# The sums of the interaction's weight pairs: made once and kept in DRAM, instead of made in each turn

## The diff under test

In turn 0 the four weight sums are made as before, and each is also stored from its buffer to a new tensor in DRAM (4 MB in all, on the queue that loads the ring). From turn 1 on VectorE makes no sums: the ring has four more units in each turn, the stored sums, each just ahead of the product that takes it, and TensorE reads them in the ring. A weight's slot is now free after its own product. The sums with n of 2 and 3 in turn 0 wait until the buffer's earlier sum has been stored.

```diff
     if inter:
-        out += [("int", 0, 0), ("int", 1, 0), ("int", 0, 1), ("int", 1, 1), ("int", 2, 0), ("int", 2, 1)]
+        sums = [[("sum", n, 0)] if i else [] for n in range(N)]
+        out += [("int", 0, 0), ("int", 1, 0), ("int", 0, 1), *sums[0], ("int", 1, 1), *sums[1], ("int", 2, 0), *sums[2],
+                ("int", 2, 1)]
     if tail:
         out += [("topz", 0, 0)]
     if inter:
-        out += [("int", 3, 0), ("int", 3, 1)]
+        out += [("int", 3, 0), *sums[3], ("int", 3, 1)]
...
+            if kind == "sum":
+                return [(S["int_c"], N * i + a + 1)]
             if kind == "int":
-                return [(S["ws_ready"], N * i + a + 1), (S["int_done"], N * i + a + 1)]
+                summed = [(S["ws_ready"], a + 1)] if i == 0 else []
+                return summed + [(S[("int_a", "int_done")[b]], N * i + a + 1)]
...
+                    if (kind, i) == ("sum", 1):
+                        sp.wait_ge(sum_stored[a % 2], 16 * (a // 2 + 1))
...
+                    src = dram["wsum"][a] if kind == "sum" else dram["wf"][unit, :, 0:size]
+                    sp.dma_start(ring_f[:, slot, 0:size], src).then_inc(ring_loaded[slot], 16)
...
+            def store_sum(n):
+                sp.wait_ge(S["ws_ready"], n + 1)
+                sp.dma_start(dram["wsum"][n], ws[n % 2][:, :]).then_inc(sum_stored[n % 2], 16)
...
             load_unit(16)
+            store_sum(0)
             store_o(NT - 1, 2)
             store_o(NT - 1, 3)
-            for k in range(17, 20):
+            load_unit(17)
+            store_sum(1)
+            for k in range(18, 20):
                 load_unit(k)
             store_o(NT - 1, 4)
             store_o(NT - 1, 5)
             load_unit(20)
+            store_sum(2)
             load_unit(21)
...
-            for k in range(22, len(BLEND)):
+            load_unit(22)
+            store_sum(3)
+            for k in range(23, len(BLEND)):
                 load_unit(k)
...
-            def weight_sum(i, n):
-                g = N * i + n
-                at = [ring_at(i, "int", n, j) for j in range(2)]
+            def weight_sum(n):
+
+                at = [ring_at(0, "int", n, j) for j in range(2)]
                 for slot, value in at:
                     dve.wait_ge(ring_loaded[slot], value)
-                if g >= 2:
-                    dve.wait_ge(S["int_c"], g - 1)
+                if n >= 2:
+                    dve.wait_ge(S["int_c"], n - 1)
+                    dve.wait_ge(sum_stored[n % 2], 16)
                 dve.tensor_tensor(ws[n % 2][:, :], ring_f[:, at[0][0], :], ring_f[:, at[1][0], :], ALU.add)\
                    .then_inc(S["ws_ready"], 1)
...
-                    weight_sum(i, 0)
+                if i == 0:
+                    weight_sum(0)
...
             def product_sums(i, n):
                 if n == 0:
                     pe.wait_ge(S["as_ready"], DT * i + 4)
-                pe.wait_ge(S["ws_ready"], N * i + n + 1)
-                w = tiles(ws[n % 2][:, :])
+                if i == 0:
+                    pe.wait_ge(S["ws_ready"], n + 1)
+                    w = tiles(ws[n % 2][:, :])
+                else:
+                    w = tiles(unit(i, "sum", n))
```

More of the change, by code:

```diff
@@ L709, in mix @@
         wo_stored = [sem(f"wo_stored{k}") for k in range(2)]
+        sum_stored = [sem(f"sum_stored{k}") for k in range(2)]
         o_stored = [sem(f"o_stored{k}") for k in range(2)]
@@ L807, in load_unit @@
                 else:
-                    unit = {"int": INT + 2 * a + b, "meas": MEAS + a, "post": POST, "topz": TOPZ, "top2": TOP2W}[kind]
+                    if (kind, i) == ("sum", 1):
+                        sp.wait_ge(sum_stored[a % 2], 16 * (a // 2 + 1))
+                    unit = {"sum": None, "int": INT + 2 * a + b, "meas": MEAS + a, "post": POST, "topz": TOPZ, "top2": TOP2W}[kind]
                     size = DT * TOP2 if kind == "top2" else UNIT
-                    sp.dma_start(ring_f[:, slot, 0:size], dram["wf"][unit, :, 0:size]).then_inc(ring_loaded[slot], 16)
+                    src = dram["wsum"][a] if kind == "sum" else dram["wf"][unit, :, 0:size]
+                    sp.dma_start(ring_f[:, slot, 0:size], src).then_inc(ring_loaded[slot], 16)
                 if (kind, a) == ("meas", 1):
@@ L1426, in _ @@
                     turned(NT - 1, 1)
-                if inter:
-                    weight_sum(i, 1)
+                if i == 0:
+                    weight_sum(1)
                 if i == 0:
@@ L1436, in _ @@
                     parts(i, 0)
-                    weight_sum(i, 2)
+                if i == 0:
+                    weight_sum(2)
                 if over:
@@ L1445, in _ @@
                     parts(i, 1)
-                    weight_sum(i, 3)
+                if i == 0:
+                    weight_sum(3)
                 if i == 0:
@@ L1802 @@
     dram["wo"] = nc.dram_tensor("wo", (2, 2, P, UNIT), F32, kind="Internal").ap()
+    dram["wsum"] = nc.dram_tensor("wsum", (N, P, UNIT), F32, kind="Internal").ap()
     dram["o"] = nc.dram_tensor("o", (NT, 2, 2, P, DT, D), F32, kind="Internal").ap()
```

## The program it belongs to

```python
attn_r = out_r @ Wo_r.T + bo_r
attn_i = out_i @ Wo_i.T + bo_i
R = jnp.einsum('bnd,ned->bne', attn_r, int_Wr) - jnp.einsum('bnd,ned->bne', attn_i, int_Wi)
I = jnp.einsum('bnd,ned->bne', attn_r, int_Wi) + jnp.einsum('bnd,ned->bne', attn_i, int_Wr)
...
phase = jnp.arctan2(Ii * Rj - Ri * Ij, Ri * Rj + Ii * Ij)
f = jnp.cos(phase) * strength[..., None]
sup_r = jnp.einsum('bijd,bjd->bd', f, R)
sup_i = jnp.einsum('bijd,bjd->bd', f, I)
```

## The kernel as it stood

| what | us |
|---|---|
| median of 3 runs | 3019.56 (3018.58 to 3019.88) |
| the profiled execution's own time | 3014.45 |
| its span in the trace | 3012.5 |
| TensorE (PE) busy | 2895.9 (96%) |
| VectorE (DVE) busy | 1841.1 (61%) |
| ScalarE (ACT) busy | 1150.5 (38%) |
| HBM traffic | 380.54 MB read, 85.99 MB written, 155 GB/s over the span |
| projections of turn 4 and of turn 5 begin, by the chain of waits | 2559.14 and 2646.74, 87.6 apart |
| weight sums (L1251), first and last start | 2271.6 and 2887.4, 32 of them, 2.28 each |

### One profiled run, no edit

The page is one execution under the profiler, slowest core; times in us unless marked ns, Lnnn a source line. Parts: engine busy times, 40 slices in busy tenths (PEclk is TensorE's granted clock), DMA queues, the critical chain, the costliest instruction groups (busy, mean ns, idle before and its releaser), DMA issues.

```text
span 3012.5 us, 33466 instructions
## 1 busy us (share of the span) xinstructions
PE 2895.9 (96%) x11760; PEld 2188.4 (73%) x11760; DVE 1841.1 (61%) x2575; ACT 1150.5 (38%) x1773; POOL 97.5 (3%) x65
## 2 busy tenths in 40 slices
PE   8999999999999999999969999999989999999985
PEld 6878878888888888878858888888876455555542
DVE  4445534355534564443425777787766998888894
ACT  4334433344323443253325555545543132233321
POOL 0000000000000000000040000000001100000000
PEclk9999999999999999999989999999999999999997
DMA  4222235522444224438881322222248656666541
GB/s 168 94 74 98 97 122 160 175 101 97 126 146 133 98 98 129 146 107 274 290 313 68 107 72 88 105 98 98 91 170 335 249 222 250 259 262 251 226 177 39
DMA packets 159025, 467.85 MB, mean 155 GB/s; under 512 B 11216, under 2 KB 76880, under 8 KB 116944
## 3 DMA queue, kind: packets, MB, share of 16 engines
q1 hardware_dynamic: 89168, 430.84, 39.5%
q10 hardware_dynamic: 68736, 35.66, 3.9%
q0 software_dynamic: 1024, 0.07, 0.0%
HBM read 380.54 MB, written 85.99 MB: 155 GB/s over the span
## 4 chain that ended last, share of the span: by engine, by line
PE 41%; ACT 4%; DVE 3%; DMA 1%; issue 1%; SPq 0%; DVEq 0%
PE bank L1566 16%; PE bank L1498 8%; PE bank L1514 6%; PE bank L1588 5%; PE bank L1527 4%; ACT k_st L908 3%; PE bank L1539 1%; PE bank L1472 1%; DMA o_sb<-wf 0%; DMA wo<-o_sb 0%; DMA ring_r<-wo 0%; ACT o_sb L950 0%; DVE pb L1368 0%; DVE work_b L1328 0%; DVE pa L1326 0%
## 5 line engine op out<-in xcount | busy, mean ns | idle before, releaser
L502 DVE TENSOR_TENSOR w_lo<-w_raw,w_hi 128x512 fp32r<-128x512 f32 x544 | 371.6, 690 | 747.3 <-ACT w_hi L365 746.4
L365 ACT CAST w_hi<-w_raw 128x512 fp32r<-128x512 f32 x544 | 331.5, 617 | 416.8 <-PE bank L644 236.8
L644 PE MATMUL bank<-x_hi,w_hi 128*128 128x512 f32 x1024 | 402.7, 393 | 14.5 <-DVE w_lo L502 14.5
L644 PE MATMUL bank<-h_hi,w_hi 128*128 128x512 f32 x1024 | 402.6, 393 | 4.3 <-ACT stage L440 3.7
L644 PE MATMUL bank<-x_hi,w_lo 128*128 128x512 f32 x1024 | 401.0, 392 | 0.0
L644 PE MATMUL bank<-x_lo,w_hi 128*128 128x512 f32 x1024 | 401.0, 392 | 0.0
L644 PE MATMUL bank<-h_lo,w_hi 128*128 128x512 f32 x1024 | 399.4, 390 | 0.0
L644 PE MATMUL bank<-h_hi,w_lo 128*128 128x512 f32 x1024 | 399.3, 390 | 0.0
L1498 PE MATMUL bank<-s_in,w_qk 128*128 128x512 f32 x1536 | 370.5, 397 | 11.7 <-POOL ident L871 11.6
L1498 PEld LDWEIGHTS bank<-s_in,w_qk 128*128 128x128 f32 x1536 | 286.9, 189 | 71.2 <-POOL ident L871 12.0
L644 PEld LDWEIGHTS bank<-x_hi,w_hi 128*128 128x128 f32 x1024 | 193.9, 189 | 56.8 <-issue 11.6
(11 more groups left out here) (157 smaller groups left out, 3529.2 us busy)
## 6 DMA issues: line engine op xcount, KB each, us to landing
ring_f<-wf SPq DMA_DIRECT2D x96, 1024.0 KB, 7.2
w_raw<-w1r SPq DMA_DIRECT2D x32, 1024.0 KB, 4.9
w_raw<-w1i SPq DMA_DIRECT2D x32, 1024.0 KB, 4.9
w_raw<-w2r SPq DMA_DIRECT2D x32, 1024.0 KB, 5.5
s<-stage ACTq DMA_DIRECT2D x128, 256.0 KB, 4.7
w_raw<-w2i SPq DMA_DIRECT2D x32, 1024.0 KB, 5.9
s_in<-s SPq DMA_DIRECT2D x32, 1024.0 KB, 7.8
o<-o_stage SPq DMA_DIRECT2D x64, 512.0 KB, 2.7
```

What stands on the lines that cost most here:

```text
L365: act.copy(w_hi[:, q, :], w_raw[:, slot, q * QC:(q + 1) * QC]).then_inc(wh_ready, 1)
L502: dve.tensor_tensor(w_lo[:, q, :], w_raw[:, slot, q * QC:(q + 1) * QC], w_hi[:, q, :], ALU.subtract).then_inc(wl_ready, 1)
L644: mm = pe.matmul(out, a_, b_, start=(kt == 0 and k == 0), stop=(kt == KT - 1 and k == 2))
```

## A guess before measuring

The prediction took TensorE to bound the kernel where the change acts; only turn 1's wait gives time back, so 3019.6 - 2.3 = 3017.3 us, with a range of 3013.5 to 3021.5.

## Measured

The kernel needs nearly the same time, 0.24% more.

| | before | after |
|---|---|---|
| median, us | 3019.09 (3016.85 to 3019.91, 12 runs) | 3025.36 (3022.67 to 3029.71, 12 runs) |
| ratio to before | | 1.0024, 95% interval 1.0015 to 1.0032 |
| span of the profiled execution | 3012.5 | 3027.9 |
| VectorE busy | 1841.1 | 1778.9 |
| HBM read, written | 380.54 MB, 85.99 MB | 409.90 MB, 90.18 MB |

The kernel became slower by 0.24%, or 6 us; 3017.3 was forecast, with 3021.5 as the upper bound. The profiled execution of before lies 4.6 us under its median (3014.45 against 3019.09) and that of after 4.4 us over its own (3029.71 against 3025.36), so the two spans differ by 15.4 us and not by 6. Of that, 6.0 us are there before the last stage begins, where the change acts on nothing: its first projection starts at 2245.30 before and 2251.31 after, and in the five experiments it starts anywhere from 2244.81 to 2249.14.

What follows compares the result with a forecast made beforehand.

Steps and rivals of the forecast that it cites:

- most of VectorE's saved time is worth nothing: Whole last stage: 28 sums of 2.28 us, 64 us, leave VectorE, but TensorE depends on nearly none of that time.
- what turn 1 gives back: Turn 1's third product: its 5.7 us wait shrinks only in part, as activation sums are still needed; 2.3 us saved.
- The slow restart: Turn 1, product after the idle time: 5.06 us against 3.60; idle time shrinks but stays, so nothing counted as gained.
- the extra loads cost nothing in the full turns: Ring in each of 7 turns: 25 units of 1 MB instead of 21, seven others ahead of each; no wait expected.
- the forecast's upper estimate: DMA share in the middle turns with the added units: roughly 0.71 x 25/21 = 0.85.
- the sums arrive 3.4 us apart: Ring in turns 1 to 7: stored sums come 3.4 us apart at products of 3.60 us.
- The strongest way to slower: Ring falls behind during the sums; 7 turns each lose 1 us waiting and 1.5 us slow restart: about 3035 us.
- turn 0's four stores ought to land before their buffers are needed again: Turn 0: the stores of the four weight sums finish before VectorE reuses their buffers; no time counted for them.

## Review

### Why the prediction was wrong

The kernel became slower, 3025.36 us against 3019.09 (ratio 1.0024), where 3017.3 and a change within 0.2% were forecast. **The main cause is the four stores of weight sums in turn 0, which stand in the one queue that also carries the attention's last pieces out and turn 1's weights in: TensorE waited 12.2 us for those weights, where it had not waited for them before.** Without the stores, and with all 28 extra loads kept, the kernel took 3014.49 us (0.9987 of before); the kernel before with nothing but the four stores added took 3024.16 us (1.0020).

- **Right: most of VectorE's saved time is worth nothing.** It lost 62.2 us of busy time, and TensorE's turns still follow at 87.6 us.
- **Right in size, with one term short: what turn 1 gives back.** The forecast was that the third product would still wait for the activation sums and would start 2.3 us earlier. Without the stores it started 104.1 us after the stage's first projection instead of 106.2, so 2.1 us earlier, and its wait was 2.5 us where the wait for the weight sum had been 5.7. The slow restart was put at nothing gained, because the idle time "shrinks and does not vanish", and that failed: after 5.67 us of idle time one product took 5.06 us instead of 3.60, with the granted clock at 0.50 in its first part, while after 2.49 us the clock stayed at 1.00 and the block of 72 matmuls (nine products' worth) took 31.17 us, 0.43 each. That is another 1.4 us, and from the stage's first projection to turn 2 the kernel without the stores took 134.7 us against 138.1. Its median is 3.6 us lower (3014.49 against 3018.07).
- **Right: the extra loads cost nothing in the full turns.** The DMA share from 2440 to 2860 us rose from 62.8% to 76.9%, under the 85% of the forecast's upper estimate, and TensorE waited for nothing there. The forecast had the sums arrive 3.4 us apart, which stands in no row: the products follow each other at 3.43 us, but in a full turn of the kernel before those that take a sum begin 6.9, 7.3 and 14.2 us apart, which leaves the ring more room. The strongest way to slower that was named, a ring that falls behind in every turn and about 3035 us, did not happen.
- **Wrong, and the step that failed: "turn 0's four stores ought to land before their buffers are needed again".** The forecast put the stores at nothing in its sum, by this one sentence without a row behind it. It did not hold. The store of sum 0 was not issued when the sum was made (2281.15) but at 2292.59, behind two other stores in the queue, and VectorE waited 7.8 us for the two buffers. And the sentence asked only who needs the buffers, not what stands behind the stores in the queue. The attention's pieces of 512 KB took up to 12.99 us to land (10.3 before), the weights for the second half of turn 1's projections (two units of 1 MB) could only be issued once all had landed, 11.2 us later than before, and the fourth store stood between them. So the second of them landed 94.0 us after the stage's first projection instead of 78.5. In the kernel before that was only about 0.4 us ahead of its use (an estimate from its issue, its 8.3 us to landing and the start of that half), and the half was ready for it only some 3 us later than before; the rest, 12.2 us, became waiting. With copies of the same size at the same places and no wait of VectorE for a sum, the wait on the ring was still 10.9 us and the kernel took 3022.69 us (1.0012): traffic in the queue is enough for most of the loss. With two of the stores moved behind those weights the wait fell to 6.9 us and the time to 3020.37 (1.0007); with 4 MB moved there and no wait of VectorE for a store it fell to 0.3, and the time to 3015.66 (0.9993).
- **The sum as it came out,** in the two traces, from the stage's first projection to turn 2's first: 12.2 of waiting and 1.4 of slow restart, 1.25 for a sum held up by its buffer's store, less 5.7 and 1.5 saved, and 1.2 more at the start of the stage (60 matmuls in 16.61 against 15.38 us, which comes before any store of a sum). That is 8.9 of the 9.7 us that the traces differ by, and the 1.2 at the start is not shown to be the stores'. It is the granted clock: TensorE had idled 8.4 us before the stage's first projection in the kernel before and 9.7 in the changed one, and over the first 8 us of the stage the clock was 0.80 on average in the one and 0.63 in the other.

The rows fit a queue that passes on in order what it was given: small stores land late when large ones are ahead, a piece in 12.99 us where the kernel's median is 2.7. The Trainium skill says of order, in "DMA: Bandwidth & Descriptors", section "Queues, rings and completion order", that each DMA engine takes a ring's descriptors in ring order. The traces agree with that rule but do not test it, because the rate was also near its top: in the crowded stretch, 2290 to 2350 us, many 1.5 us slices of the changed kernel's traffic stand at 421 to 431 GB/s and none above. The same page of the Trainium skill, section "Where 436 GB/s comes from", gives 435 GB/s as the ceiling of the ports to SBUF, and the trace agrees; the same section says that transfers between HBM and SBUF are held to about 358 GB/s, and this trace, with five slices in a row at 426, does not bear that out.

What stays open: why the lower clock at the start of the stage lasted longer in the four kernels with early stores or copies (0.63 to 0.65 on average over the first 8 us, 60 matmuls in 16.5 to 16.6 us) than in the three without (0.77 to 0.83, 15.2 to 15.6 us), although no store had been issued by then. TensorE's wait just before was 9.0 to 9.7 us there and 8.4 to 8.8 here, and with one trace of each kernel this can be chance. Also open is how the loss of the two early stores divides between VectorE's waits and the queue, since no run took one without changing the other's traffic. And the medians differ by 6.3 us (interval 4.5 to 9.7, as shares of 3019) where the traces of this stretch differ by 9.7: the changed kernel's executions spread by 7 us among themselves, and each trace is only one of them.

### What to carry to other kernels

A result that is computed once and reused saves only what the bounding engine waited for, so read that first; then look at the turn that makes it, since that turn carries all of the stores. A store does not cost its buffer alone: in a queue that also carries what others wait for, every megabyte ahead of them is a delay of some 2.5 us once the queue is full (an estimate, 1 MB at the 420 GB/s or so of the crowded stretch), and a wait for "all landed" behind it collects all of those. That a kernel shows no wait on a load does not mean that the load has time to spare: here it had about 0.4 us. Put such a store behind the last load that the next stage needs, or check for each thing behind it how much slack it has.

### What the runs showed of the hardware that was not expected

- A DMA of fixed size had no fixed time: the 512 KB stores of the attention's pieces land in a median of 2.7 us over the kernel, and in the stretch where turn 0 fills the ring in 2.8 to 10.3 us before the change and 2.8 to 13.0 after it.
- What a restart costs did not follow the length of the wait. After 12.2 us of idle time 48 matmuls took 12.91 us instead of 11.48, after 6.9 us (two stores late) 13.78, after 10.9 us (copies) 12.54, and after 2.5 and 2.9 us a block lost nothing. What differs is how long the granted clock stood at 0.50 after the restart: some 3.7 us, 5.6 us and 3.0 us in the first three, while it never left 1.00 in the other two. A granted clock of 0.50 is the lower of TensorE's two levels, 1.2 GHz. The Trainium skill, "TensorE: Matmul & The Clock Gate", section "What's actually happening", gives 1.2 GHz as the level after idling; the trace agrees.
- Copies of 1 MB from DRAM to DRAM took about as long in the filled queue as stores of 1 MB from SBUF, 8.4 to 14.8 us against 9.1 to 13.5.
